# A two-layer retention network with a gated side branch: both layer norms scaled on ScalarE, input norm sharing its statistics

**Profile.** One profiled execution on the slowest core, in us unless ns is written; L12 is line 12 of the kernel. 1 busy time (PEld: TensorE's weight loads), 2 busy tenths in 40 slices (PEclk: granted clock), 3 DMA queues, 4 the chain that ended last, 5 costly groups with the idle time before them and its releaser, 6 DMA issues.

```text
span 207.6 us, 5571 instructions
## 1 busy us (share of the span) xinstructions
PE 191.1 (92%) x2074; PEld 158.9 (77%) x2074; DVE 161.4 (78%) x498; ACT 99.1 (48%) x261; POOL 142.0 (68%) x164
## 2 busy tenths in 40 slices
PE   0378798999999999989999999999999999999994
PEld 0155675787887789788888888978778986989994
DVE  1679999999999998997698957869953898683530
ACT  1216445385546564625563476243777046263340
POOL 3535589889969997886976498498444867846500
PEclk9999999999999999999999999999999999999999
DMA  6995000000000000001000000000000000000010
GB/s 104 299 254 153 2 3 0 3 2 3 5 2 3 0 3 0 3 0 30 0 3 27 0 3 0 3 25 5 0 0 3 18 12 5 0 25 3 2 52 27
DMA packets 14195, 5.62 MB, mean 27 GB/s; under 512 B 6724, under 2 KB 13656, under 8 KB 14168
## 3 DMA queue, kind: packets, MB, share of 16 engines
q1 hardware_dynamic: 10760, 4.80, 8.7%
q10 hardware_dynamic: 3408, 0.46, 1.6%
HBM read 4.21 MB, written 1.05 MB: 25 GB/s over the span
## 4 chain that ended last, share of the span: by engine, by line
PE 66%; DVE 21%; POOL 6%; issue 3%; DMA 2%; ACT 1%; DVEq 0%; POOLq 0%
PE X L1269 11%; PE X L1259 10%; PE SC L1187 7%; PE SC L1217 6%; PE X L1231 6%; PE X L1294 5%; PE X L1285 4%; PE X L1286 4%; DVE sc L753 3%; DVE nrm L700 3%; PE X L1196 3%; PE X L1243 3%; DVE rsin L737 2%; DVE lin L700 2%; POOL rs L533 2%
## 5 line engine op out<-in xcount | busy, mean ns | idle before, releaser
L545 POOL TENSOR_TENSOR grs<-gsum,half 128x16 f32<-128x16 f32 x16 | 46.6, 2913 | 6.9 <-DVE gsum L767 6.9
L316 ACT ACTIVATE hT<-X,vcol 128x256 f32<-128x256 f32 x64 | 26.7, 472 | 14.9 <-PE X L1259 14.6
L1259 PE MATMUL X<-y2T,w 128*128 128x256 f32 x128 | 33.2, 388 | 0.0
L1269 PE MATMUL X<-w,hT 128*128 128x128 f32 x256 | 32.6, 276 | 0.0
L753 DVE TENSOR_TENSOR sc<-SC,msk 128x512 f32<-128x512 f32 x48 | 31.3, 680 | 1.6 <-PE SC L1217 1.5
L1269 PEld LDWEIGHTS X<-w,hT 128*128 128x128 f32 x256 | 30.7, 192 | 0.9
L533 POOL TENSOR_TENSOR rs<-ve,half 128x2 f32<-128x2 f32 x40 | 28.7, 716 | 3.1
L568 POOL TENSOR_TENSOR sc<-scraw,msk 128x512 f32<-128x512 f32 x16 | 20.8, 1298 | 11.9 <-ACT scraw L293 11.9
L539 POOL TENSOR_TENSOR qk<-rcos,rsin 128x512 f32<-128x512 f32 x16 | 20.6, 1287 | 11.2 <-DVE rsin L737 11.0
L1187 PE MATMUL SC<-wqkv,xT 128*128 128x384 f32 x64 | 25.1, 517 | 1.2 <-ACT xT L261 1.2
L1259 PEld LDWEIGHTS X<-y2T,w 128*128 128x128 f32 x128 | 22.5, 190 | 4.8 <-issue 0.8
(11 more groups left out here) (69 smaller groups left out, 362.1 us busy)
## 6 DMA issues: line engine op xcount, KB each, us to landing
w<-in_L_attn_ffn_w SPq DMA_DIRECT2D x4, 256.0 KB, 4.5
out<-xall SPq DMA_DIRECT2D x8, 128.0 KB, 1.8
xall<-in_L_attn_X SPq DMA_DIRECT2D x4, 128.0 KB, 4.4
rot<-in_rotation SPq DMA_DIRECT2D x2, 256.0 KB, 4.5
xall<-in_L_attn_X SPq DMA_DIRECT2D x1, 512.0 KB, 6.2
msk<-in_masks ACTq DMA_DIRECT2D x1, 193.0 KB, 3.3
qint<-in_L_ffn_w_gate SPq DMA_DIRECT2D x1, 192.0 KB, 5.2
qint<-in_L_ffn_w_up SPq DMA_DIRECT2D x1, 192.0 KB, 5.3
```

Source lines behind the costliest of these rows:

```text
L316: h = nc.scalar.activation(hT[u % BUF][:, f, :], X[FFN_IN[k][u]][:, r * S:(r + 1) * S], ACT.Silu, bias=col(B1 + s * NF + f))
L545: nc.gpsimd.tensor_tensor(grs[u % BUF][:, :], gsum[u % BUF][:, :], half[:, :], ALU.pow).then_inc(grstd_ready, 1)
L1259: m = mm(X[FFN_IN[k][u]][:, r * S:(r + 1) * S], w1[s][:, f * P:(f + 1) * P], y2T[u % BUF][:, :], start=True, stop=True)
L1269: m = mm(X[FFN_OUT[u]][:, t * P:(t + 1) * P], hT[u % BUF][:, f, t * P:(t + 1) * P], w2[s][:, f, :], start=first and (t, f) == (0, 2 * k), ...
```

**Old kernel.**

| | before |
|---|---|
| time, median of 3 | 209.46 us |
| profiled execution | 209.35 us, span 207.6 us |
| TensorE busy | 191.1 us (92%) |
| VectorE busy | 161.4 us (78%) |
| GpSimd busy | 142.0 us (68%) |
| ScalarE busy | 99.1 us (48%) |
| TensorE / VectorE busy in the first 10 us | 1.28 / 3.68 us |
| chain that ended last, by engine | PE 66%, DVE 21%, POOL 6%, issue 3%, DMA 2%, ACT 1% |
| GpSimd add on 128x2 (x40) / pow on 128x2 (x40) / pow on 128x16 (x16), mean | 207 / 716 / 2913 ns |

**Reference program.**

```python
xn = layernorm(x)                      # no weights; x is (8, 256, 128) f32
for i in range(2):                     # X starts as xn
    Xn = layernorm(X) * ln1_w[i] + ln1_b[i]
    Q, K, V = Xn @ WQ[i], Xn @ WK[i], Xn @ WV[i]        # 8 heads of 16
    Q, K = rotate(Q), rotate(K)
    Y = groupnorm(((Q @ K.T) * decay) @ V) * gn_w[i] + gn_b[i]
    Y = (silu(Xn @ WG[i]) * Y) @ WO[i] + X
    Yn = layernorm(Y) * ln2_w[i] + ln2_b[i]
    X = silu(Yn @ ffn_w1[i] + ffn_b1[i]) @ ffn_w2[i] + ffn_b2[i] + Y
side = (silu(xn @ wg.T) * (xn @ wu.T)) @ wd.T           # int32 weights / 127
return x + X + side
# layernorm(v) = (v - mean) * (var + 1e-5) ** -0.5 over the last 128
```

**Patch.** The diff does five things. The two LNs of each unit are applied by ScalarE as `scale * x + shift`, with `shift = -mean * root` made by two more GpSimd operations. The LN1 of layer 0 is computed from the raw input: its root comes from the same variance `v` as that of the input norm, as `(v * (1 + eps) + eps * eps) ** -0.5`, so its second set of statistics is gone. The load of the masks is issued by SyncE right behind the first rows of the input, no longer by ScalarE. TensorE begins with twelve products of zeros, and VectorE writes the vector weights (`vec_out`) right after the first input norm. The order of the steps on all engines, and which PSUM bank each step uses, are new throughout; of the order only the beginnings are shown.

```diff
             sp.dma_start(rows_of(xall, 0), rows_of(x_v, 0)).then_inc(ld_x[0], 16)
+            sp.dma_start(msk[:, :], masks).then_inc(ld_msk, 16)
...
         def _(act):
-            act.dma_start(msk[:, :], masks).then_inc(ld_msk, 16)
...
+            def ln_normalise(k, dst, src, root, shift):
+                for t in range(T):
+                    b = nc.scalar.activation(dst[:, t, :], src[:, t, :], ACT.Identity, bias=shift[:, t:t + 1], scale=root[:, t, :])
+                b.then_inc(ln_done[k], 1)
+
+            def ln1_norm(u):
+                s, j = UNITS[u]
+                need(x_turned, u - BUF + 1)
+                need(ln_shift[s], j + 1)
+                if s == 0:
+                    x_landed(need, j)
+                    ln_normalise(1, nrm[u % BUF], rows_of(xall, j), rs0[:, j, :, 1:2], mean_off[0][:, j, :])
+                else:
+                    need(layer_ready, unit_of(0, j) + 1)
+                    ln_normalise(1, nrm[u % BUF], rows_of(lin[1], j), rs[1][:, j, :].unsqueeze(2), mean_off[1][:, j, :])
+
+            def ln2_norm(u):
+                need(y_turned, u - BUF + 1)
+                need(yres_ready, u + 1)
+                need(ln_shift[2], u + 1)
+                ln_normalise(2, nrm2[u % BUF], yres[u % BUF], rs[2][:, u, :].unsqueeze(2), mean_off[2][:, u, :])
...
             nc.scalar.activation(act_warm[:, :], half[:, 0:1], ACT.Silu)
-            side_input(0)
+            ln1_norm(0)
             x_affine(0)
-            side_weight_out(0)
+            ln1_norm(1)
             x_affine(1)
             values(0)
-            side_input(1)
+            side_input(0)
+            side_weight_out(0)
+            ln1_norm(2)
...
+            def mean_shift(k, i, root):
+                nc.gpsimd.tensor_tensor(mean_neg[k][:, i, :], mv[k][:, i, :, 0], neg[:, :], ALU.mult).then_inc(ln_negated[k], 1)
+                need(ln_negated[k], i + 1)
+                need(ln_rstd[k], i + 1)
+                nc.gpsimd.tensor_tensor(mean_off[k][:, i, :], mean_neg[k][:, i, :], root, ALU.mult).then_inc(ln_shift[k], 1)
+
             def ln_root(k, i):
                 need(ln_mv[k], i + 1)
                 nc.gpsimd.tensor_tensor(ve[k][:, i, :], mv[k][:, i, :, 1], eps[:, :], ALU.add).then_inc(ln_eps[k], 1)
                 need(ln_eps[k], i + 1)
                 nc.gpsimd.tensor_tensor(rs[k][:, i, :], ve[k][:, i, :], half[:, 0:T], ALU.pow).then_inc(ln_rstd[k], 1)
+                mean_shift(k, i, rs[k][:, i, :])
+
+            def input_roots(j):
+                need(ln_mv[0], j + 1)
+                nc.gpsimd.tensor_tensor(vv[:, j, :, :], mv[0][:, j, :, 1:2].broadcast_to([P, T, 2]), grow[:, :, :],
+                                        ALU.mult).then_inc(ln_grown, 1)
+                need(ln_grown, j + 1)
+                nc.gpsimd.tensor_tensor(ve0[:, j, :, :], vv[:, j, :, :], eps0[:, :, :], ALU.add).then_inc(ln_eps[0], 1)
+                need(ln_eps[0], j + 1)
+                nc.gpsimd.tensor_tensor(rs0[:, j, :, :], ve0[:, j, :, :], half[:, 0:2 * T].rearrange("p (t a) -> p t a", a=2),
+                                        ALU.pow).then_inc(ln_rstd[0], 1)
+                mean_shift(0, j, rs0[:, j, :, 1])
...
-            ln_root(0, 0)
-            ln_root(1, 0)
-            ln_root(0, 1)
-            ln_root(1, 1)
-            ln_root(0, 2)
+            input_roots(0)
+            input_roots(1)
+            input_roots(2)
             rotate_sum(0)
...
             def input_norm(j):
-                ln_normalise(0, j, rows_of(lin[0], j), rows_of(xall, j))
+                need(ln_rstd[0], j + 1)
+                ln_normalise(0, rows_of(lin[0], j), rows_of(xall, j), mv[0][:, j, :, :], rs0[:, j, :, 0:1])
...
             def ln1_stats(u):
-                s, j = UNITS[u]
-                if s == 0:
-                    need(ln_done[0], j + 1)
-                else:
-                    need(layer_ready, unit_of(0, j) + 1)
-                ln_statistics(1, u, rows_of(lin[s], j))
-
-            def ln1_norm(u):
-                s, j = UNITS[u]
-                need(x_turned, u - BUF + 1)
-                ln_normalise(1, u, nrm[u % BUF], rows_of(lin[s], j))
+                _, j = UNITS[u]
+                need(layer_ready, unit_of(0, j) + 1)
+                ln_statistics(1, j, rows_of(lin[1], j))
...
-            def ln2_norm(u):
-                need(y_turned, u - BUF + 1)
-                ln_normalise(2, u, nrm2[u % BUF], yres[u % BUF])
...
+            nc.vector.memset(pe_warm[:, :], 0.0).then_inc(warm_ready, 1)
             input_stats(0)
             input_norm(0)
-            ln1_stats(0)
+            vec_out()
             input_stats(1)
-            ln1_norm(0)
             centre_values(0)
-            input_norm(1)
-            vec_out()
-            ln1_stats(1)
             input_stats(2)
+            rotate_cos(0)
...
+            def warm_up(times):
+                need(warm_ready, 1)
+                for _ in range(times):
+                    mm(SC[:, 3, 0:P], pe_warm[:, :], pe_warm[:, :], start=True, stop=True)
...
+            warm_up(11)
+            vec_turn()
+            warm_up(1)
+            x_turn(0)
             side_turn(0)
-            vec_turn()
-            x_turn(0)
             project(0, 0)
             project(0, 1)
```

More of the change, by code:

```diff
@@ L346, in _ @@
             side_silu(0, 0)
+            gate(0)
             scores_copy(0)
-            gate(0)
+            ln1_norm(3)
+            gate(1)
+            side_silu(0, 1)
             qk_evacuate(1)
-            side_weight_out(2)
[L351 to L357, removed]
+            y_square(0)
+            side_input(1)
+            x_affine(2)
+            side_silu(0, 2)
+            x_affine(3)
+            gate(2)
+            scores_copy(1)
+            side_silu(1, 0)
+            side_silu(1, 1)
+            y_square(1)
+            ln2_norm(0)
+            side_weight_out(2)
+            side_silu(1, 2)
+            y_affine(0)
             values(2)
-            side_silu(0, 2)
             qk_evacuate(2)
             values(3)
-            side_silu(1, 0)
-            y_affine(0)
             ffn_silu(0, 0)
-            side_silu(1, 1)
             ffn_silu(0, 1)
+            side_input(2)
+            scores_copy(2)
             qk_evacuate(3)
-            scores_copy(2)
-            gate(2)
+            y_square(2)
             gate(3)
+            ln1_norm(4)
+            ln2_norm(1)
+            x_affine(4)
+            side_silu(2, 0)
+            scores_copy(3)
             y_affine(1)
-            scores_copy(3)
-            y_square(2)
-            x_affine(4)
+            ln1_norm(5)
+            x_affine(5)
+            y_square(3)
+            values(4)
             ffn_silu(1, 0)
[L376 to L379, removed]
             qk_evacuate(4)
@@ L432, in _ @@
             x_affine(10)
-            ffn_silu(6, 1)
+            ln1_norm(11)
             side_silu(3, 0)
             x_affine(11)
-            gate(9)
+            ln2_norm(7)
+            side_silu(3, 1)
+            y_square(9)
+            gate(10)
+            values(10)
+            side_silu(3, 2)
+            ln1_norm(12)
             y_affine(7)
-            side_silu(3, 1)
+            qk_evacuate(10)
+            values(11)
             ffn_silu(7, 0)
-            values(10)
+            side_input(4)
@@ L469, in _ @@
+            y_square(11)
+            x_affine(13)
+            side_silu(4, 2)
+            values(12)
+            ffn_silu(8, 1)
+            y_affine(9)
             qk_evacuate(12)
             values(13)
+            ffn_silu(9, 0)
+            scores_copy(12)
+            side_silu(5, 0)
+            side_silu(5, 1)
+            qk_evacuate(13)
+            ffn_silu(9, 1)
+            ln2_norm(10)
+            y_square(12)
+            gate(12)
+            scores_copy(13)
+            ln2_norm(11)
@@ L487, in _ @@
+            ln1_norm(14)
+            ffn_silu(11, 1)
+            x_affine(14)
+            side_input(6)
+            ln2_norm(12)
+            gate(13)
+            side_silu(5, 2)
+            ln1_norm(15)
+            y_affine(12)
             y_square(13)
             x_affine(15)
-            side_input(6)
-            gate(15)
[L491 to L505, removed]
+            values(14)
+            qk_evacuate(14)
+            ffn_silu(12, 0)
+            gate(14)
+            values(15)
+            side_silu(6, 0)
+            ffn_silu(12, 1)
+            scores_copy(14)
+            qk_evacuate(15)
+            side_silu(6, 1)
@@ L506, in _ @@
+            y_square(14)
+            scores_copy(15)
+            side_silu(6, 2)
+            ln2_norm(13)
+            y_affine(13)
+            side_input(7)
+            ffn_silu(13, 0)
+            y_square(15)
+            gate(15)
             ffn_silu(13, 1)
+            side_silu(7, 0)
+            side_silu(7, 1)
+            ln2_norm(14)
             y_affine(14)
+            side_silu(7, 2)
             ffn_silu(14, 0)
```

(209 more changed lines are left out.)

1066 lines of the change are left out of this document (439 added, 627 removed).

**Outcome.** The edit saved 1.4% of the run time.

The changed kernel takes 206.50 us (median of 4 runs, 205.53 to 207.31), the kernel before 209.45 us (median of 4, 209.34 to 209.48). The ratio is 0.9858, with a 95% interval of 0.9841 to 0.9875: 1.4% faster, 2.95 us. The runs after are spread over 1.8 us, those of before over 0.14 us. The profiled execution of after took 205.53 us, the fastest of the four, with a span of 203.7 us.

What follows compares the result with a forecast made beforehand. The prediction took TensorE to bound the kernel from about 11 us on, its records at 40 to 80 us partly stretched by waiting. Start 3 and middle 3.5 us: 209.5 - 3 - 3.5 = 203 us, range 198.5 to 207.5.

Steps and rivals of the forecast that it cites:

- The start term: At the beginning: first projection at about 9 us instead of 11.52 and shortened by zeros; 3 to 4 us, counted as 3.
- The zeros: At the beginning: products run while TensorE is idle make the first projection take about 1.5 us, where it took 2.92.
- the middle term: Between 40 and 80 us: VectorE relieved of about 28 us, GpSimd the next limit, so only 3.5 us off the end.
- The longer GpSimd chain: Behind each LN, 0.4 us more in GpSimd's queue, with LNs waiting in ScalarE's order, holds up TensorE: 211 us; slower 0.07.
- The loads of the engines: Whole kernel: VectorE about 28 us lighter, ScalarE about 22 us heavier at some 0.35 us a step, GpSimd 8 to 10 heavier.

Runs made afterwards that it cites:

- the one-line kernel: The masks' load issued by SyncE right behind the first input rows, not by ScalarE, against the kernel before: 209.03 us, ratio 0.9990.

**Why the prediction was right in direction and wrong in size.**

The direction was right, and the time lay in the range, but the gain is 2.95 us where 6.5 us were forecast: 3 us from an earlier start and 3.5 us from the relief of VectorE in the middle.

**The main cause of the gain is the start.** Before, TensorE did 48.0 us of work in the 50 us from 40 us on (work is the count of its matmuls times what each takes back to back at the full clock). So what a kernel is ahead by at 40 us is what it gains, less what later waits take back; the changed kernel is ahead by 4.4 us. It gets ahead because the first two units (a unit is one layer of one sequence) come through sooner: first rows of the input 1.2 us earlier, one round of LN less, vector weights written earlier, and the rotation of the second unit ahead of a VectorE step that centres the second layer's value weights and must wait until about 17.6 us for their load. The size of each of these parts was not measured by itself. With these changes to the start alone, and every LN left on VectorE, the kernel took 207.14 us: 2.3 us of the gain. With only the centring step put back in front of the rotation, the changed kernel took 209.47 us: all of the gain was lost, though ScalarE still scaled both LNs.

**The start term, forecast 3 us, was about right (2.3 us with the start alone changed), but partly by luck.** The first projection was expected at about 9 us and came at 8.55 us. That by itself gains nothing: with the centring step put back, the first projection still started at 8.53 us and ran at full clock, and the kernel was no faster than before. With the masks' load moved alone the first projection came 1.0 us earlier and the time fell by 0.4 us, an amount that its interval doesn't tell from none; with the shared statistics alone the time rose by 0.6 us; with the centring step moved alone it fell by 0.3 us, which isn't told from none either. An early chain and an open gate behind it gain only together. The prediction did not look for the next wait behind the first projection, and the diff moved that step for it.

**The zeros were expected to shorten the first projection to 1.5 us; in the profiled run it took 2.71 us.** The trace shows the granted clock at 0.50 (1.2 GHz) from 8.8 to 12.2 us. TensorE's zeros end at 5.8 us but for one more product at 6.75 us; it waited in between, and again for 0.65 us ahead of the projection. But with the centring step put back, a kernel with the same zeros and the same kind of gaps (0.88 us ahead of the projection) kept full clock and took 1.53 us for it; there the clock fell at 21.5 us, after a wait of 4.09 us. So the zeros can do what was expected and don't do it reliably, and what decides it is not shown. Without the zeros the kernel took 205.89 us against 206.50, and its runs were spread over 0.4 us instead of 1.8. So the zeros gained nothing in the median. The Trainium skill, "TensorE: Matmul & The Clock Gate", Part 1, says that the half rate is the default state, that activity releases it and idleness brings it back, and that the point of change differs between runs; the traces agree as far as the fall came at 8.8 us in one kernel and at 21.5 us in the other.

**The step that failed is the middle term, forecast 3.5 us.** The prediction inferred from VectorE's 38.14 busy us of 40 and from its 21% of the chain that TensorE's records between 40 and 80 us must be stretched by waiting, so that a lighter VectorE would release TensorE. The matmuls, at their full-clock durations, nearly fill that stretch: 48.0 us of work in the 50 us from 40 us on. The changed kernel, with VectorE 22.4 us lighter, did no more there: 152.8 us of work between 40 and 200 us, before 153.4. The direct test says the same: 26 of VectorE's 64 LN scalings left out took 7.4 us off VectorE and 0.3 us off the time (209.24 against 209.54), and on top of the early start they gave nothing that can be measured (207.18 against 207.14). What is left of the gain beside the start is 0.65 us, or 1.25 us without the zeros.

**The longer GpSimd chain, named as the way to end slower, is not shown to cost anything.** The lead of the changed kernel falls from 4.4 us of work at 40 us to 3.1 at 60 us. The chain that ended last, in the window from 26 to 46 us of the changed kernel (start us, us, what), runs almost wholly through GpSimd and ends in LNs on ScalarE:

```profile
31.45 0.18 POOL mean_neg L604
31.69 0.20 POOL mean_off L607
31.89 1.23 POOL qk L633
33.12 2.87 POOL grs L639
...
43.74 1.26 ACT nrm L281 x3
...
45.14 0.41 PE X L1295 x2
```

But TensorE's only wait for such an LN is 0.25 us, at 45.14 us; its longest in these 20 us, 0.69 us at 57.87, is for VectorE's `zT`, which took 1.49 us beside a GpSimd addition of 128x512 where its mean before was 0.49. And the kernel with the start alone changed has a similar loss (3.8 us of lead at 40 us, 2.4 at 60, 1.6 at 90) without the new operations on GpSimd.

**Left open, with a candidate.** Without zeros the changed kernel is 1.25 us faster than the one with the start alone changed (205.89 against 207.14). No run separates the scaling on ScalarE from the new order of the rest. The traces show one difference: with the start alone changed TensorE waits 0.85 us at 44.82, 0.48 at 90.00 and 0.24 at 148.42 us for LNs that VectorE scales, the first two of which run beside GpSimd operations on 128x512 and take 1.67 and 1.94 us for two tiles; with the scaling on ScalarE it waits 0.25 us in all. The changed kernel has a new wait of 0.7 us for `zT` instead. So what the shift to ScalarE is worth seems to lie in single LNs that come late, and not in VectorE's load, which is ruled out up to the 7.4 us that were taken off.

The loads of the engines came out near their estimates: VectorE's groups add up to 27.6 us less (28 forecast; its busy time fell by 22.4, since they overlap), GpSimd 8.5 us heavier (8 to 10), ScalarE 24.5 us heavier (22), with 0.49 us for a scaling of 128x128 and not 0.35.

**What to carry to other kernels.**

To see whether the critical engine has room in a stretch, count its work there at full-speed durations; neither its busy share nor another engine's 95% tells it. A step that waits for a late load and stands in an engine's fixed order is a gate for all behind it. Here moving it gained next to nothing while the chain arrived late (209.28 against 209.54 us), and the whole gain hung on it once the chain arrived early (209.47 against 206.50), so change both together. Before padding an idle engine to raise its clock, compare the median and the spread of several runs with and without the padding; one profile can show either.

**What the runs showed of the hardware.**

- The first load of the input landed 1.2 us earlier (first statistics at 3.34 us, before 4.51) when the 193 KB of masks were queued behind it on the same queue and not beside it on ScalarE's; the one-line kernel shows it alone (3.32 us). The Trainium skill, "DMA: Bandwidth & Descriptors", Queues, rings and completion order, says that each DMA engine goes round the queues that have work, packet by packet; a second queue with a large transfer then slows the first, which fits.
- The page of before grants full clock throughout, yet the first projection took 2.92 us and later ones 1.46 to 1.56 us; in all nine profiled kernels without zeros the first one took 2.90 to 2.93 us. A clock row at the very start need not show the half rate. The Trainium skill, "TensorE: Matmul & The Clock Gate", Seeing it yourself, warns that these records are not always reliable; the durations decide.
- A scaling of two 128x128 tiles on VectorE takes 0.60 us alone and 1.54 us beside a GpSimd addition of 128x512 (the row at 16.55 us below); the same on ScalarE took 0.87 to 0.89 us wherever it stood in the first 20 us. The Trainium skill, "GPSIMD Engine Reference", Specifications, says that GpSimd shares its SBUF interfaces with VectorE, with contention where VectorE's instruction runs in a 2-port mode or has two inputs in SBUF; the stretched scaling agrees, though no row shows the mode it ran in. The timeline of the kernel with the start alone changed:

```profile
16.55 1.54 DVE L729 TENSOR_SCALAR lin<-xall,mv,rs_ 128x128 f32<-128x128 f32 x2
...
16.71 1.30 POOL L565 TENSOR_TENSOR qk<-rcos,rsin 128x512 f32<-128x512 f32 x1 [0.23 <-DVE rsin L768]
```

- Cutting a VectorE scaling from 128 to 8 columns saves 25 to 70 ns of 350 to 440 (443 to 418 and 352 to 282 ns): such an instruction is relieved by leaving it out, not by narrowing it.
- GpSimd's power costs 704 to 716 ns for 2 elements in each partition, 1015 for 4 and about 2910 for 16.
